# The last batch of a mixture-of-experts layer computed densely through all experts instead of by dispatch

### Which function is being tuned?

```python
x = _layernorm(x + hyena_convolution(x))        # 8 batches x 256 tokens x 256 features
x = _layernorm(x + gated_mlp_with_fwht(x))
x = _layernorm(x + attention(x))
x = _layernorm(x + _L1_ffn_ref(x, ...))         # the stage that is changed:

TOPK, CAP, E, H = 6, 128, 64, 32
su = x_flat @ w_shared_up; y_s, g_s = jnp.split(su, 2, axis=-1)
shared = jax.nn.silu(g_s) * y_s @ w_shared_down
scores = jax.nn.sigmoid(x_flat @ w_gate)
_, topk_idx = jax.lax.top_k(scores, TOPK)
w = jnp.take_along_axis(scores, topk_idx, axis=-1); w = w / w.sum(-1, keepdims=True)
flat_e = topk_idx.reshape(-1)
pos = ...                                       # running number of the token in its expert
valid = pos < CAP                               # tokens beyond 128 per expert are dropped
x_disp = jnp.zeros((E, CAP, C)).at[flat_e, pos].set(x_flat[token_ids], mode='drop')
g_r, v_r = jnp.split(jnp.einsum('ecd,edh->ech', x_disp, w_up), 2, axis=-1)
out_r = jnp.einsum('ech,ehd->ecd', jax.nn.silu(g_r) * v_r, w_down)
y_ts = jnp.where(valid[:, None], out_r[flat_e, pos_c], 0.0)
routed = (y_ts.reshape(N, TOPK, C) * w[:, :, None]).sum(axis=1)
return shared + routed
```

### What was edited?

The last batch (7) is no longer sent. After its routing, its 256 tokens go through all 64 experts, four at a time, in 16 steps (`q_...`): both up-projections for 256 columns, the hidden values multiplied by a gate that is zero for experts not chosen, and the down-projection summed in one PSUM bank over all experts with the shared expert. These steps are interleaved with the groups of the other seven batches, three steps behind (`LAG`). The groups start after seven batches are sent, ahead of the last batch's routing in the written order. Batch 6 gets a message buffer of its own, the first five sends of batch 5 move a turn forward, and both messages are built earlier. To make room in PSUM, the groups' transposes use one bank, and both halves are copied out by ScalarE; the first product uses one bank instead of two. A group's load waits for an earlier group's reads, not for its scatter, with four buffers for six. The final sum takes seven batches, and its loads also wait for the last dense step.

```diff
@@ -43,9 +43,13 @@
...
+ROW_BANKS = (1, 3, 4, 7)
 RTOK = TOK // ROUNDS
 GROUPS = ET
-XBUF, YBUF, KBUF = 6, 3, 4
+XBUF, YBUF, KBUF = 4, 3, 4
+DENSE = NB - 1
+LAG = 3
+EARLY = 5
 
...
         LAST_BUT_ONE = """R.ln1 B.up0 R.ln2 C.qv B.up1 R.tr B.up2 R.logit B.up3 S.send C.q B.up4 C.qt B.up5
-                          B.up6 C.s0 C.s1 C.p0 C.s2 R.route B.up7 B.down0 B.down1 R.pos C.p1 R.slot C.s3 C.p2 C.p3
-                          C.den B.down2 B.down3 C.spread B.ln1 R.copy C.out0 C.out1 B.ln2 C.square
+                          B.up6 C.s0 C.s1 C.p0 C.s2 R.route B.up7 B.down0 B.down1 R.pos C.p1 R.slot R.copy C.s3
+                          T.early C.p2 C.p3 C.den B.down2 B.down3 C.spread B.ln1 C.out0 C.out1 B.ln2 C.square
                           B.tr""".split()
-        LAST = """R.ln1 C.qv R.ln2 R.tr R.logit R.route R.pos C.q S.send H.0 C.qt C.s0 C.s1 C.p0 C.s2 H.1 C.p1 R.slot
-                  R.copy T.send C.s3 C.p2 C.p3 C.den C.spread H.2 C.out0 C.out1 C.square""".split()
-        LAST_ROUTING = "R.ln1 R.ln2 R.tr R.logit R.route R.pos R.slot R.copy T.send H.3".split()
+        LAST = """R.ln1 C.qv R.ln2 R.tr R.logit R.route R.pos C.q S.rest H.0 C.qt R.slot C.s0 C.s1 R.copy T.send C.p0
+                  C.s2 H.1 C.p1 C.s3 C.p2 C.p3 C.den C.spread H.2 C.out0 C.out1 C.square""".split()
+        EXPERTS = """R.ln1 R.ln2 X.begin X.0 R.tr R.logit X.1 R.route R.pos X.2 R.gates H.3""".split() + \
+            [f"X.{n}" for n in range(LAG, GROUPS + LAG + 1)]
...
         def sent_before(eng, b):
 
-            if not (isinstance(b, int) and b == 0):
+            if not (isinstance(b, int) and b in (0, NB - 2)):
                 eng.wait_ge(s_sent, b * 16 * LT * TOPK)
...
+
+        def message_of(b):
+
+            return (send_6, slots_6) if isinstance(b, int) and b == NB - 2 else (send, slots)
...
@@ -379,16 +399,18 @@
             sp.dma_start(wex[:, ET, :], wexp[ET, :, 0:3 * D]).then_inc(s_wexs, 16)
             sp.dma_start(wex[:, 0:ET, :], wexp[0:ET, :, 0:3 * D].rearrange("j p w -> p j w")).then_inc(s_wex, 16)
 
-            sp.wait_ge(s_sent, NB * 16 * LT * TOPK)
+            sp.wait_ge(s_sent, DENSE * 16 * LT * TOPK)
             for j in range(GROUPS):
                 if j >= XBUF:
-                    sp.wait_ge(s_gy[(j - XBUF) % YBUF], 16 * EPT * ((j - XBUF) // YBUF + 1))
+                    sp.wait_ge(S["g_tr"], 2 * (j - XBUF) + 2)
+                    sp.wait_ge(S["g_mt"], 4 * (j - XBUF) + 4)
                 rows = xdisp[j * EPT * CAP:(j + 1) * EPT * CAP, :].rearrange("(e p) w -> p e w", p=P)
                 sp.dma_start(gx[:, j % XBUF, :, :], rows).then_inc(s_gx[j % XBUF], 16)
 
             for n in range(YBUF):
                 sp.wait_ge(s_gy[n], 16 * EPT * len(range(n, GROUPS, YBUF)))
-            for b in range(NB):
+            sp.wait_ge(S["q_dn"], ET)
+            for b in range(DENSE):
...
-                nc.scalar.activation(send[:, :, 0:D], lnC[:, :, :], ACT.Copy).then_inc(S["c_copy"], 1)
...
-            layers(act, steps)
-
...
+            def g_half(j, h):
...
-                nc.scalar.activation(gxT[:, j % 2, 0, :], bank[2][:, :], ACT.Copy).then_inc(S["g_xa"], 1)
+                nc.scalar.activation(gxT[:, j % 2, h, :], bank[2][:, :], ACT.Copy).then_inc(S["g_x"], 1)
...
+            def q_tanh(k):
+
+                act.wait_ge(S["q_up"], k + 1)
+                if k >= 2:
+                    act.wait_ge(S["q_g"], k - 1)
+                nc.scalar.activation(dth[:, k % 2, :], bank[5][:, 0:L], ACT.Tanh, scale=0.5).then_inc(S["q_th"], 1)
+
+            def q_widen(k):
+
+                if k == 0:
+                    at(act, "c_gates", 0, 1, 1)
+                if k >= 2:
+                    act.wait_ge(S["q_gt"], k - 1)
+                nc.scalar.activation(wide[:, k % 2, :, :].rearrange("p t (e h) -> p t e h", e=EPT),
+                                     kept[:, :, k * EPT:(k + 1) * EPT].unsqueeze(3).broadcast_to([P, LT, EPT, EH]),
+                                     ACT.Copy).then_inc(S["q_wide"], 1)
+
+            def x_begin():
+                g_half(0, 0)
+                g_half(0, 1)
+
+            def x_step(n):
+
+                if LAG <= n < GROUPS + LAG:
+                    q_tanh(n - LAG)
+                if n + 1 < GROUPS:
+                    g_half(n + 1, 0)
+                if n < GROUPS:
+                    g_tanh(n)
+                if 1 <= n <= GROUPS:
+                    g_rows(n - 1)
+                if n + 1 < GROUPS:
+                    g_half(n + 1, 1)
+                if LAG <= n < GROUPS + LAG - 1:
+                    q_widen(n - LAG + 1)
+
+            steps["R.gates"] = lambda _: q_widen(0)
+            steps["X.begin"] = lambda _: x_begin()
+            steps.update({f"X.{n}": lambda _, n=n: x_step(n) for n in range(GROUPS + LAG + 1)})
+            layers(act, steps)
+
+            for s, b in enumerate((DENSE, *range(DENSE))):
+                at(act, "e_ln", s, LT, LT)
+                act.dma_start(out[:, b * LT:(b + 1) * LT, :], lnE[:, s % 2, :, :]).then_inc(s_out[s % 2], 16)
...
-            layers(pe, steps, hadamard)
-
-
-            def g_turn(j):
-
-                pe.wait_ge(s_gx[j % XBUF], 16 * (j // XBUF + 1))
-                for h, freed in enumerate(("g_xa", "g_xb")):
-                    if j:
-                        pe.wait_ge(S[freed], j)
-                    for i in (0, 1):
-                        for c in range(DT):
-                            last = tr(bank[2 + h][:, (i * DT + c) * P:(i * DT + c + 1) * P],
-                                      gx[:, j % XBUF, 2 * h + i, c * P:(c + 1) * P], ident)
-                    last.then_inc(S["g_tr"], 1)
+
+            def g_turn(j, h):
+
+                if h == 0:
+                    pe.wait_ge(s_gx[j % XBUF], 16 * (j // XBUF + 1))
+                if j == 0 and h == 0:
+                    at(pe, "c_key", NB - 2, 1, 1)
+                else:
+                    pe.wait_ge(S["g_x"], 2 * j + h)
+                for i in (0, 1):
+                    for c in range(DT):
+                        last = tr(bank[2][:, (i * DT + c) * P:(i * DT + c + 1) * P],
+                                  gx[:, j % XBUF, 2 * h + i, c * P:(c + 1) * P], ident)
+                last.then_inc(S["g_tr"], 1)
...
+                    at(pe, "h_h", 2, 1, 1)
+                else:
+                    pe.wait_ge(S["g_h"], j)
+                pe.wait_ge(S["g_x"], 2 * j + 2)
...
+                            last = mm(bank[0][i * EH:(i + 1) * EH, q * CAP:(q + 1) * CAP], wex[:, j, cols],
...
-                    last = mm(bank[4 + i][:, 0:D], gh[k, j % 2, :], wex[k, j, 2 * D:3 * D], start=True, stop=True)
...
-            g_turn(0)
-            for j in range(GROUPS):
-                if j + 1 < GROUPS:
-                    g_turn(j + 1)
-                g_up(j)
-                if j:
-                    g_down(j - 1)
-            g_down(GROUPS - 1)
-
-            for b in range(NB):
+            def q_up(k):
+
+                if k == 0:
+                    at(pe, "c_x3", DENSE, 2, 2)
+                    at(pe, "h_h", ROUNDS - 1, 1, 1)
+                else:
...
+                        last = mm(halves(bank[5])[:, q, :], wex[:, k, q * D + c * P:q * D + (c + 1) * P],
+                                  x3T[:, c, DENSE * L:(DENSE + 1) * L], start=c == 0, stop=c == DT - 1)
...
+            def q_gates(k):
+
+                pe.wait_ge(S["q_wide"], k + 1)
+                pe.wait_ge(S["g_h"], min(k + LAG, GROUPS))
...
+                for t in range(LT):
+                    last = tr(bank[0][:, D + t * P:D + (t + 1) * P], wide[:, k % 2, t, :], ident)
+                last.then_inc(S["q_gt"], 1)
+
+            def q_down(k):
+
+                if k == 0:
...
+                pe.wait_ge(S["q_h"], k + 1)
+                for t in range(LT):
+                    last = mm(halves(bank[6])[:, t, :], dh[:, k % 2, t * P:(t + 1) * P], wex[:, k, 2 * D:3 * D],
+                              start=False, stop=k == ET - 1, skip_group_check=True)
+                last.then_inc(S["q_dn"], 1)
+
+            def x_begin():
+                g_turn(0, 0)
+                g_turn(0, 1)
+
+            def x_step(n):
+
+                if LAG <= n < GROUPS + LAG:
+                    q_up(n - LAG)
+                if n + 1 < GROUPS:
+                    g_turn(n + 1, 0)
+                if LAG <= n < GROUPS + LAG:
+                    q_gates(n - LAG)
+                if n < GROUPS:
+                    g_up(n)
+                if 1 <= n <= GROUPS:
+                    g_down(n - 1)
+                if n + 1 < GROUPS:
+                    g_turn(n + 1, 1)
+                if n > LAG:
+                    q_down(n - LAG - 1)
+
+            steps["X.begin"] = lambda _: x_begin()
+            steps.update({f"X.{n}": lambda _, n=n: x_step(n) for n in range(GROUPS + LAG + 1)})
+            layers(pe, steps, hadamard)
+
+            for b in range(DENSE):
                 pe.wait_ge(s_back[b % KBUF], 16 * (b // KBUF + 1))
```

(186 more changed lines are left out.)

116 lines of the change are left out of this document (50 added, 66 removed).

### What did one profiled run look like?

How to read it: one execution, slowest core, us unless ns; L and a number is a source line. 1 busy time by engine, 2 the same in 40 slices (tenths; PEclk the granted TensorE clock), 3 DMA queues, 4 the chain that set the end, 5 groups by cost and what they waited for, 6 DMA issues and landing times. The chain is left out here.

```text
span 711.9 us, 10471 instructions
## 1 busy us (share of the span) xinstructions
PE 535.3 (75%) x3382; PEld 387.9 (54%) x3382; DVE 457.2 (64%) x1399; ACT 236.6 (33%) x463; POOL 337.8 (47%) x396
## 2 busy tenths in 40 slices
PE   3537888999999999999999997975633177670594
PEld 1325776767768668668668756643222155450362
DVE  3774655957987987987977977466424074550186
ACT  1211503525616615615616523522511043330000
POOL 2904303205115716716716717618463447777375
PEclk9568999999999999999999999896765587985698
DMA  9999930000000200200200200119000356652892
GB/s 346 355 274 319 385 121 1 0 1 1 1 1 0 81 17 0 87 8 0 89 6 0 85 0 7 59 47 355 25 12 4 111 167 203 214 180 103 353 406 74
DMA packets 46117, 80.08 MB, mean 113 GB/s; under 512 B 4438, under 2 KB 36258, under 8 KB 45568
## 3 DMA queue, kind: packets, MB, share of 16 engines
q1 hardware_dynamic: 35248, 57.14, 24.2%
q0 software_dynamic: 7680, 17.22, 6.8%
q10 hardware_dynamic: 3152, 5.26, 2.0%
HBM read 38.67 MB, written 45.68 MB: 118 GB/s over the span
## 5 line engine op out<-in xcount | busy, mean ns | idle before, releaser
L1476 POOL DMA_INDIRECT xdisp<-send,slots x96 | 99.1, 1032 | 31.1 <-issue 31.1
L492 ACT ACTIVATE store_c<-ps 128x1024 f32<-128x1024 f32 x64 | 61.3, 1025 | 58.3 <-PE ps L770 58.0
L1493 POOL DMA_INDIRECT routed<-mix_gy,mix_where x64 | 62.3, 973 | 34.6 <-issue 17.4
L713 PE MATMUL ps<-w_sb,hT 128*128 128x256 f32 x256 | 61.9, 392 | 2.2 <-DVE hT L1083 2.2
L702 PE MATMUL ps<-x1hi,w13hi 128*128 128x256 f32 x256 | 60.4, 317 | 3.3 <-DVE hT L1083 3.1
L1416 POOL TENSOR_TENSOR rstdA<-mvA,ln_eps 128x2 f32<-128x2 f32 x8 | 1.6, 195 | 127.7 <-DVE mvA L991 127.7
L1441 POOL TENSOR_TENSOR rs<-rs,mhalf 128x20 f32<-128x20 f32 x16 | 56.7, 3558 | 0.6
L713 PEld LDWEIGHTS ps<-w_sb,hT 128*128 128x128 f32 x256 | 48.1, 194 | 15.0 <-issue 5.0
L630 PE MATMUL ps<-xT,win 128*128 128x256 f32 (+1 forms) x192 | 53.4, 426 | 3.4 <-ACT uc L428 1.2
L873 PE MATMUL ps<-ident_sb,mix_gx 128*128 128x128 f32 x128 | 22.7, 335 | 42.4 <-DMA mix_gx<-xdisp 42.4
L702 PE MATMUL ps<-x1lo,w13hi 128*128 128x256 f32 x256 | 51.8, 284 | 0.0
(11 more groups left out here) (221 smaller groups left out, 1221.9 us busy)
## 6 DMA issues: line engine op xcount, KB each, us to landing
routed<-send SPq DMA_DIRECT2D x1, 12288.0 KB, 82.4
mix_wex<-routed SPq DMA_DIRECT2D x8, 1536.0 KB, 8.9
xdisp<-send SPq DMA_DIRECT2D x1, 8832.0 KB, 48.8
mix_gx<-xdisp SPq DMA_DIRECT2D x16, 552.0 KB, 4.5
mix_wex<-in_wexp SPq DMA_DIRECT2D x1, 6144.0 KB, 19.7
xtok<-in_x SPq DMA_DIRECT2D x1, 2048.0 KB, 17.8
w13raw<-in_w SPq DMA_DIRECT2D x2, 1024.0 KB, 20.8
out<-mix_lnE ACTq DMA_DIRECT2D x8, 256.0 KB, 2.2
```

What stands on the lines that cost most here:

```text
L492: nc.scalar.activation(prob[n % 2][:, 2 * p:2 * p + 2, :], ps[:, 3 + 2 * p:5 + 2 * p, :], ACT.Exp)\
L713: last = mm(halves(bank[1])[:, t, :], hT[:, h, t * P:(t + 1) * P], w2_sb[:, h, :], start=h == 0, stop=h == HT - 1)
L1476: Gp.indirect_dma_start(out=xdisp, out_offset=bass.IndirectOffsetOnAxis(ap=slots[:, t, k:k + 1], axis=0), in_=send[:, t, :], in_offset=Non ...
L1493: Gp.indirect_dma_start(out=routed, out_offset=bass.IndirectOffsetOnAxis(ap=where[:, j, i:i + 1], axis=0), in_=gy[:, j % YBUF, i, :], in_o ...
```

### How long did it take before?

| | |
|---|---|
| median of 3 runs (lowest to highest) | 716.77 us (714.07 to 717.84) |
| the profiled execution, its own time | 713.67 us |
| its span in the trace | 711.9 us |
| TensorE, VectorE, ScalarE, GpSimd busy | 75%, 64%, 33%, 47% of the span |
| last send of the last batch lands; first expert group lands | 562.6 us; 566.5 us |
| last scatter lands; first rows for the final sum land | 659.8 us; 666.1 us |

### What did the forecast say?

From the last batch's routing on, latencies were taken to bound the kernel: sends, groups' load, products and scatter, final sum. 38 - 11 + 5 = 32 us less, 716.8 to 685 us, range 670 to 704.

### Faster or slower?

New time over old: 0.954, so faster.

| | before | after |
|---|---|---|
| median (lowest to highest), us | 716.17 (714.07 to 717.84) | 683.65 (678.65 to 686.05) |
| the profiled execution, its span, us | 713.67, 711.9 | 686.05, 684.2 |
| TensorE, VectorE, ScalarE, GpSimd busy, us | 535, 457, 237, 338 | 570, 462, 255, 322 |

The ratio is 0.954, 95% interval 0.947 to 0.961. The profiled execution before is 2.5 us under its median and the one after 2.4 us over its own, so the traces differ by 27.7 us where the medians differ by 32.5 us.

A forecast was written before the change was run, and what follows sets the result against it.

The forecast's parts named there:

- groups 38 us earlier: Start of the expert groups: batch 6's sends end by about 517 us, TensorE reaches groups near 524 us, 38 us earlier.
- a joint step takes about 5.6 us, near GpSimd's 5.1 us: Group plus dense step on TensorE: 3.5 us and 2.0 us, about 5.6 us, near GpSimd's four scatters at 5.1 us.
- 25 us for the first three group steps, 73 us for thirteen joint ones, 10 us for the dense ones left over: Groups stage, from TensorE's start on the groups: 108 us in all for 97 before, so 11 us come back.
- the final sum loses 5 us: End of the kernel: one batch of eight drops from the 46 us behind the first landed load, some 5 us less.
- the single banks make each joint step a chain of 8 us: Rival, joint steps: chain through TensorE, ScalarE and VectorE, some 8 us each; 36 us more, 721 us; slower given 0.04.

### Why was the prediction right?

**Main cause of the measured outcome.** Before, nothing of the expert groups could start until the last batch had gone through attention, normalisation, routing, its message and twelve sends of GpSimd; the last send landed at 562.6 us. With the last batch computed densely, only seven batches are waited for, the last send lands at 522.3 us, and the last scatter of the groups at 635.35 us in place of 659.85 us. The dense work that replaces the sends costs little, because it is put into the time that TensorE used to spend waiting (it was busy for 43.1 of the 63 us from 577 to 640 us): a kernel with it taken out was only 7 us faster, 676.5 us for 683.7. What shows the dense batch as the cause is a pair of runs: the kernel before with the reordered sends and loads released by reads, its last batch still sent, took 710.8 us; the whole change takes 683.7 us. 27 of the 32 us come only with the dense batch. The worths of the parts are not to be added up, as each was measured beside different others.

**What the earlier start is worth.** The 40.3 us by which the last send lands earlier are not all needed. With the last batch's routing written ahead of the groups, the groups started 10.5 us later than in the changed kernel, the last scatter landed at the same time (635.2 us), and the kernel took 685.1 us. What sets the time is the first dense step, which needs the last batch's routing and its part of the shared expert: it started at 549.9 us in the changed kernel and at 551.4 us in that one, and from there TensorE's work lies end to end.

**The step "groups 38 us earlier".** The size is near, 40.3 us, but what releases the groups was taken wrongly. The sends were expected to end by about 517 us, so that TensorE would start on the groups when the last batch's attention ends, near 524 us. The last send landed at 522.3 us: GpSimd stood idle for 3.1 us until batch 6's message was complete, and began its twelve sends at 506.2 us. The first load took another 3.9 us, while TensorE waited, so that TensorE began at 526.25 us: the sends and the load held it, not the attention. The forecast also counted from a landed send before (562.6 us) to TensorE's start after (524 us), which leaves out a load; that the size came out so well is in part luck. The changed kernel with the sends put back in the old order and one message buffer took 694.4 us, so this part is worth 10.8 us of the total while the dense batch is there.

**The step "a joint step takes about 5.6 us, near GpSimd's 5.1 us".** That the step is TensorE's work laid end to end beside GpSimd's scatters is right. The sum, 5.49 us, came out by luck: both of its terms missed, by 0.9 us each, in opposite directions. The dense half was put at 2.0 us and takes 2.91 us: the row of 256-column matmuls before has 96 instructions for 48 matmuls in the code (8 batches, two tiles, three row pairs), as each f32 matmul is two instructions, and the division took the price of one. In the changed kernel eight instructions, four matmuls, take 1.73 us, 0.43 us each. The group's half was put at 3.5 us, a mean over a stage whose granted clock was between 0.70 and 0.85 from 560 to 640 us, that is, part of the time at 1.2 GHz; it takes 2.58 us with the clock granted at 1.00 (2.4 GHz). The kernel before had groups of 2.67 us too, where TensorE did not wait (574.85 to 577.52 us). The joint steps keep TensorE busy for 20.00 of every 20 us, and the clock stays up. The Trainium skill, "FP8 and Floating Point Precision", section TensorE Precision Notes, says that true FP32 takes four passes through the array; an estimate by those passes at 2.4 GHz is 256 x 4 / 2.4 = 427 ns, and the trace agrees with 0.43 us. The Trainium skill, "TensorE: Matmul & The Clock Gate", Part 1, says that the throttled state is the default and activity releases it; the trace agrees, with 1.00 granted in the busy windows of the changed kernel and 0.50 from 540 to 560 us before, where TensorE was busy for 3.7 of 20 us.

**Why the added work is nearly free.** GpSimd scatters a group by four indirect DMAs, 1.28 us from start to start. Before, it did so without a pause from 576.9 to 658.4 us, 81.5 us for 64, and TensorE waited 19.6 us for loads between 577 and 640 us. The joint step of 5.49 us is only 0.37 us above GpSimd's 5.12, thirteen times, 4.8 us. With the dense work taken out the 64 scatters took 82.6 us, with it 93.9 us. From the ninth to the last the difference is 4.4 us (74.8 for 70.4 us); the rest is mostly a pause of 6.2 us ahead of the ninth, the first of the third group, while TensorE was on the routing, the last shared expert and the first dense step. That it is the dense products, and not a chain of waits through the single banks, that lengthen the step is shown by the same run: it keeps the single banks, and its scatters are back at 1.28 us each.

**The step "25 us for the first three group steps, 73 us for thirteen joint ones, 10 us for the dense ones left over".** Counted from TensorE's start on the groups, as in the forecast, they took 23.7 us (526.25 to 549.92), 72.8 us and 12.7 us (622.7 to 635.35). The last was ended not by the dense steps, as put, but by GpSimd: the last dense product was through at about 634.5 us, and the last scatter landed at 635.35 us. Against a forecast of 632 us (524 + 108) that is 3.4 us late: +2.3 us at the start, -1.3, -0.2 and +2.7 us in the three parts.

**The step "the final sum loses 5 us".** It lost 3.2 us, from 52.0 to 48.9. Dividing the stage behind the first landed load by its eight batches was too simple, for its end is paid once: TensorE took 36.3 us for eight batches and 32.0 us for seven, and what followed its last product took 9.5 us before and 10.5 us after.

**The other side, "the single banks make each joint step a chain of 8 us".** This did not happen: TensorE waited 1.5 us in all for the copies out of its transpose bank. A step of 8.0 us did appear in a run, for another reason. With the groups' loads waiting for a scatter in place of reads, and only four buffers, the changed kernel took 709.1 us, 25 us more. The prediction gave that release no term; with four buffers and without it most of the gain would not be there. On the kernel before, the reordered sends with five buffers for six gained nothing (717.4 us), and with the release on reads added they gained 4.9 us (710.8 us). The release without the sends was not tried; before, with six buffers, the scatters already ran without a pause.

**What nearly cancels.** -40.3 us at the start, +15.8 us between the last send and the last scatter, -3.2 us at the end give the -27.7 us between the traces. The forecast was -38, +11 and -5, 32 us in all, so by the traces it promised 4.3 us too much. That the median, 683.65 us, lies within 1.4 us of the forecast 685 us is in part luck: the profiled executions are 2.5 us under the median before and 2.4 us over it after. Why the four executions after spread from 678.65 to 686.05 us was not looked into.

### What carries over to other kernels?

When a pipelined stage must wait for everything that is sent, ask what the last piece alone costs; computing that piece without sending, even with over ten times its arithmetic (64 experts for 6), can be cheap if it fits beside a stage that another engine paces. Compare the joint step with the pace of the other engine first: here 5.49 with 5.12 us. Then ask what the first joint step waits for, since an earlier start of the other work gains nothing beyond it. Count a matmul's instructions in its row before dividing by them, take its price from a stretch at the clock that the new stage will have, and when buffers are given up, follow the ring of each one from its release to its next use, step by step.

### What was unexpected in the runs?

GpSimd's indirect DMAs of 128 rows, where they follow one another without a wait, mostly start 1.28 us apart in all eight traces, whether TensorE is idle or busy 20.00 of 20 us and whether they go to the dispatch table or to the routed rows. A whole f32 matmul of 256 columns took 0.43 us at the full granted clock, as two instructions. And starting the groups 10.5 us later cost nothing that could be measured (685.1 us, 683.62 to 689.27, for 683.7 us, 678.65 to 686.05), as the first dense step moved by only 1.5 us.
